# Row-tile dispatch in plain fp32, expert weights loaded inside the batch loop, routing of batch 2 moved

## The chip, the cores and the metric

The kernel runs on one core of one Trainium2 chip. The metric is device time in microseconds (us), median of three runs. The engines are TensorE (PE, with its weight load as PEld), VectorE (DVE), ScalarE (ACT), GpSimd (POOL) and SyncE (SP, which issues most transfers).

## The reference

Four batches of 512 rows go through a token mixing (1024 to 256 features), a neighbourhood attention with a residual, and a routed expert layer with a residual. Only the last part is changed:

```python
# h: (4, 512, 256); 32 experts x 4 sets = 128 slots; groups of 32 consecutive rows
grouped = layernorm(h).reshape(B, 16, 32, 256)
logits = einsum('bgtd,des->bgtes', grouped, controller) + tie
perm = (logits == max(logits, over t))          # one row of each group per slot
dispatched = einsum('bgtd,bgtes->bgesd', grouped, perm)
inner = relu(einsum('bgesd,desf->bgesf', dispatched, f1) + bias)
intermediate = einsum('bgesf,esfd->bgesd', inner, f2)
out = h + einsum('bgesd,bgtes->bgtd', intermediate, perm)
```

Everything is float32. Each slot of each group picks one of the group's 32 rows ("dispatch"), passes it through its own small two-layer network, and the result is added back to that row.

## The kernel before, in words

A batch is four tiles of 128 rows, the whole input 16 tiles. The program is written out by hand, engine by engine, with semaphores; each of the eight PSUM banks has a numbered list of jobs, `filled[k]` counts what PE finished in bank k and `copied[k]` what was taken out, and `room(k, job)` makes PE wait until the bank is free. A loop over b = 0, 1, 2 (L587) does the attention of batch b beside the token mixing of batch b+1. The attention of batch 3 and the expert layer follow it as straight code.

The routing of a batch is `turn_xn2` (8 transposes of the normalised rows, copied by ACT as a high part and by DVE as the rest), `route` (6 products into one bank), and on DVE `route_ties`, `route_max` and `route_pick`, which leaves `permT`. `turn_perms` and `keep_perms` turn it back into `perm_rows`.

Dispatch of a tile t (L636) contracts over all 128 rows of the tile, which hold four groups. So that the groups don't mix, `spread_perm` (DVE, L1108, for one tile POOL, L1438) writes a 128 x 512 operand with the permutation of each group in its own columns and zeros elsewhere. The products are in fp32r, so `row_parts` (POOL, L1384 and L1386) first splits each tile of rows into a high and a low part. A tile takes four products of 512 columns. The operands are double buffered four tiles deep (`spread(t)`, `x_cur_high`, `x_cur_low`). ACT copies the banks to `dispT` (L954), DVE the last two.

Four rounds of experts follow: `expand` (L694, first layer, 64 products of 64 columns in tiles of 32 output rows), `contract` (L713, second layer, row tiles of 64), copies to `interT`, and a last stage that turns the results and adds them to the rows. SP issues the loads of the first-layer weights: `f1_early` (rounds 0 and 1) in the loop, `f1_late` (rounds 2 and 3) at L355 after the routing of batch 3, and of the second-layer weights `f2_sb` at L353, once the last product of the attention has read `v_bd`, whose place they take.

At the end of the loop for b = 2, DVE runs four `spread_perm`, then the value rows 0 and 1, `second_norm`, then value rows 2 and 3. POOL runs four `row_parts` ahead of the power (L1374) that gives `second_norm` its factor.

Of the kernel before, what the change touches and what calls it, by code (L numbers as in the profile page):

```python
# [26 lines left out]
P = 128  # L27
# [6 lines left out]
BLK = 16  # L34
# [36 lines left out]
def build(nc, x, w_taps, w_sum, qkv_w, qkv_b, rpb, proj_w, proj_b, controller, f1, f_bias, f2, ties, out):  # L71
# [7 lines left out]
    with ExitStack() as ctx:  # L79
# [45 lines left out]
        perm_more = place("perm_more", 2, 4, P, dt=F32R)  # L125
# [17 lines left out]
        gmax = place("gmax", SEQ // GROUP)  # L143

# [14 lines left out]
        at[0] = x_cur_from = phase_start  # L159
        x_cur_high, x_cur_low = (place(f"x_cur_{n}", 4, C, dt=F32R) for n in ("high", "low"))  # L160
        perm_bd = place("perm_bd", 2, 4, P, dt=F32R)
        x_cur_end = at[0]
# [9 lines left out]
        f1_late = place("f1_late", 2, 2, GROUP, FF)  # L172
        innerT = place("innerT", SLOTS, NG)
        interT = (place("interT_a", NG, EXPERTS), interT_b)
        at[0] = x_cur_from
        mixed = place("mixed", 2, 4, C)
        y_sb = place("y_sb", 4, C)
        assert at[0] <= x_cur_end
# [16 lines left out]
        x_high_done = sem("x_high_done")  # L195
# [13 lines left out]
        cur_ready, perm_turned, perm_made = sem("cur_ready"), sem("perm_turned"), sem("perm_made")  # L209
        f1_loaded = [sem(f"f1_loaded{i}") for i in range(4)]  # L210
        f2_loaded = sem("f2_loaded")
# [23 lines left out]
        END0, END1, END2, END3 = XN_TURN[0] + 1, XN_TURN[1] + 1, L2 + 3, L3 + 2  # L235
# [7 lines left out]
        def spread(t):  # L243
            return (perm_bd if t % 4 < 2 else perm_more)[:, t % 2, :, :]

        def dispatch_bank(t, half):
            return (6 if t % 2 or t == 0 else 4) + half

        def dispatch_job(t, half):
            if t % 2 or t == 0:  # L250
                return LW + (t + 1) // 2
            return LW + (2 if half else 4) + t // 2 - 1

        ENDW = [dispatch_job(NT - 2, half) + 1 for half in range(2)] + [dispatch_job(NT - 1, half) + 1 for half in range(2)]
        MIX0 = [END0, END1, END2, END3, ENDW[0] + 2, ENDW[1] + 2, ENDW[2], ENDW[3]]
        COMB0 = [n + jobs for n, jobs in zip(MIX0, (6, 6, 5, 5, 0, 0, 5, 5))]


        @block.sync
        def _(sp):  # L260
# [7 lines left out]
            def spread_kv(b, jw, j3, first):  # L268
# [14 lines left out]
                for part, blks in enumerate((slice(0, NBLK // 2 - 1), slice(NBLK // 2 - 1, NBLK))):  # L283

                    sp.wait_ge(v_written[part], 16 * (b + 1))
                    for g in range(4):
                        windows = bass.AP(v_scratch.tensor, BLK * blks.start * C + 64 * g,
                                          [[C, KEYS], [BLK * C, blks.stop - blks.start], [1, 64]])
                        sp.dma_start(v_bd[32 * g:32 * g + 32, blks, g, :, :].rearrange("p n a c -> p n (a c)"), windows).then_inc(v_spread[part], 16)
# [52 lines left out]
            def load_f1(f1_sb, rounds):  # L342
                for rnd in rounds:
                    for k in range(2):
                        sp.dma_start(f1_sb[:, rnd % 2, k, :, :].rearrange("p e f -> p (e f)"),
                                     f1_d[:, k, GROUP * FF * rnd:GROUP * FF * (rnd + 1)]).then_inc(f1_loaded[rnd], 16)
# [1125 lines left out]
```

## Time and profile before

| | |
|---|---|
| median of 3 runs | 258.34 us (258.33 to 258.57) |
| the profiled execution | 257.98 us, of which the span of its instructions is 256.2 us |
| granted TensorE clock | 0.999 of full speed |
| PE matmul / PEld / DVE / ACT / POOL busy | 241.0 / 208.3 / 179.7 / 124.7 / 80.6 us |
| code blocks fetched for PE | 25, 0.41 MB |

Times of single rows are counted from the first instruction. The loop for b = 2 ends near 162 us, the attention of batch 3 near 182 us, dispatch near 201 us, the experts near 227 us.

### The profile page before, as it was taken

What the parts mean: (1) busy time and instruction counts of PE and PEld (TensorE: products, weight loads), DVE (VectorE), ACT (ScalarE), POOL (GpSimd) and SP (SyncE); (2) the same over time, 40 slices, a digit from 0 to 9 for tenths busy, and PEclk for the clock granted to TensorE, in tenths of its full rate; (3) what the DMA queues carried; (4) which work ended last, traced back from release to release, by engine and by line L of the source; (5) the groups of instructions that cost most, each with busy time, mean ns of one, the idle gap of its engine ahead of it and who ended that gap; (6) DMA issues with size and microseconds to landing.
All of it is one profiled execution on the core that took longest, in us unless ns stands there. A gap on an engine that the chain in (4) does not pass through costs nothing.

```text
span 256.2 us, 7666 instructions
## 1 busy us (share of the span) xinstructions
PE 241.0 (94%) x3160; PEld 208.3 (81%) x3160; DVE 179.7 (70%) x401; ACT 124.7 (49%) x245; POOL 80.6 (31%) x99
## 2 busy tenths in 40 slices
PE   7899899999999999999999999999888688989995
PEld 7899689997888998888899798878666588976662
DVE  3656726688758687948778779897996355666773
ACT  5543653446442445552435556275787344553331
POOL 8802401314511123530131387282898000000000
PEclk9999999999999999999999999999999999999999
DMA  6934959720059631026800804935999700002222
GB/s 203 347 57 113 297 171 189 239 85 3 0 125 190 182 118 48 4 44 175 114 3 0 301 31 86 192 59 108 189 194 198 298 5 3 5 0 83 84 84 82
DMA packets 35895, 30.17 MB, mean 118 GB/s; under 512 B 21286, under 2 KB 31766, under 8 KB 35862
## 3 DMA queue, kind: packets, MB, share of 16 engines
q1 hardware_dynamic: 33558, 29.15, 46.2%
q10 hardware_dynamic: 2304, 0.55, 1.1%
q8 instruction: 25, 0.41, 0.7%
q14 instruction: 8, 0.07, 0.1%
HBM read 23.28 MB, written 4.35 MB: 108 GB/s over the span
## 4 chain that ended last, share of the span: by engine, by line
PE 81%; DVE 10%; issue 3%; POOL 3%; ACT 2%; ACTq 0%; POOLq 0%; DVEq 0%
PE bank L385 24%; PE bank L375 19%; PE bank L713 6%; PE bank L484 5%; PE bank L466 4%; PE bank L742 4%; PE bank L550 3%; PE bank L694 3%; PE bank L644 3%; PE bank L645 2%; PE bank L498 2%; PE bank L519 1%; PE bank L391 1%; PE bank L524 1%; PE bank L521 1%
## 5 line engine op out<-in xcount | busy, mean ns | idle before, releaser
L1392 POOL TENSOR_TENSOR score<-score,row_max 128x512 f32<-128x512 f32 x16 | 16.8, 1049 | 67.9 <-DVE row_max L1064 67.9
L1010 DVE TENSOR_TENSOR xT_low<-bank,xT_high 128x512 fp32r<-128x512 f32 x32 | 20.6, 685 | 16.3 <-ACT xT_high L784 16.2
L784 ACT CAST xT_high<-bank 128x512 fp32r<-128x512 f32 x32 | 17.4, 596 | 18.7 <-PE bank L375 18.7
L805 ACT COPY h<-bank 128x256 f32<-128x256 f32 x16 | 6.0, 373 | 25.1 <-DVE stat L1020 25.1
L375 PE MATMUL bank<-ident,x_sb 128*128 128x128 f32 x128 | 17.0, 275 | 0.5 <-ACT f_biasT L780 0.4
L954 ACT COPY dispT<-bank 128x512 f32<-128x512 f32 x30 | 15.6, 606 | 3.8 <-PE bank L645 3.7
L780 ACT COPY mixed<-bank 128x512 f32<-128x512 f32 x16 | 9.4, 586 | 15.4 <-PE bank L375 15.4
L1342 DVE COPY mixed<-bank 128x512 f32<-128x512 f32 x16 | 11.1, 692 | 7.9 <-PE bank L375 7.8
L375 PE MATMUL bank<-ident,interT_a 128*128 128x128 f32 x64 | 15.6, 285 | 0.9 <-DVE interT_b L762 0.9
L466 PE MATMUL bank<-k_bd,q_eo 128*32 128x128 f32 x512 | 15.6, 274 | 0.0
L375 PEld LDWEIGHTS bank<-ident,x_sb 128*128 128x128 f32 x128 | 14.1, 141 | 1.8 <-issue 1.6
L713 PE MATMUL bank<-inner_bd,f_sb 64*128 64x128 f32 x256 | 15.1, 274 | 0.0
L466 PEld LDWEIGHTS bank<-k_bd,q_eo 128*32 128x32 f32 x512 | 13.5, 110 | 1.7 <-issue 1.7
L375 PE MATMUL bank<-ident,interT_b 128*128 128x128 f32 x64 | 14.8, 273 | 0.0
L713 PEld LDWEIGHTS bank<-inner_bd,f_sb 64*128 64x128 f32 x256 | 14.5, 188 | 0.3
L375 PEld LDWEIGHTS bank<-ident,interT_a 128*128 128x128 f32 x64 | 9.0, 140 | 6.8 <-issue 5.8
L1386 POOL TENSOR_TENSOR x_cur_low<-xn,x_cur_high 128x256 fp32r<-128x256 f32 x16 | 14.1, 880 | 1.3
L385 PE MATMUL bank<-w_tok_high,xT_high 128*128 128x256 f32 x96 | 14.3, 291 | 0.0
L1399 POOL TENSOR_TENSOR att<-att,row_inv 128x256 f32<-128x256 f32 x12 | 7.5, 622 | 21.2 <-DVE att L1076 21.2
L817 ACT ACTIVATE q_eo<-bank,q_bias,q_scale 128x512 f32<-128x512 f32 x16 | 11.2, 775 | 5.3 <-PE bank L385 3.5
L385 PE MATMUL bank<-w_tok_low,xT_high 128*128 128x256 f32 x96 | 13.5, 283 | 0.0
L385 PE MATMUL bank<-w_tok_high,xT_low 128*128 128x256 f32 x96 | 13.5, 283 | 0.0
(172 smaller groups left out, 633.8 us busy)
## 6 DMA issues: line engine op xcount, KB each, us to landing
x_sb<-x SPq DMA_DIRECT2D x16, 512.0 KB, 5.9
f_sb<-L_ffn_f SPq DMA_DIRECT2D x16, 256.0 KB, 10.3
v_bd<-v_scratch SPq DMA_DIRECT2D x16, 136.0 KB, 4.2
v_scratch<-v_sb SPq DMA_DIRECT2D x8, 256.0 KB, 2.2
f_early<-L_ffn_f SPq DMA_DIRECT2D x4, 512.0 KB, 5.3
f_late<-L_ffn_f SPq DMA_DIRECT2D x4, 512.0 KB, 11.4
out<-y_sb SPq DMA_DIRECT2D x16, 128.0 KB, 1.7
v_bd<-v_scratch SPq DMA_DIRECT2D x16, 120.0 KB, 3.0
```

Of the source, the lines that this page charges most:

```text
L375: last = nc.tensor.transpose(bank[i][0:m, n:n + k], s, ident[0:k, 0:k])
L385: last = nc.tensor.matmul(out, lhs, rhs, start=(n == 0), stop=(n == len(passes) - 1))
L466: last = nc.tensor.matmul(bank[4 + t][32 * c:32 * c + 32, n * P:(n + 1) * P], q_eo[:, half, blk, :, :].rearrange("p a q -> p (a q)"), k_bd ...
L484: last = nc.tensor.matmul(bank[4 + t][32 * c:32 * c + 32, n * P:(n + 1) * P], probT[:, t % 2, n, 32 * c:32 * c + 32], v_bd[:, blk, :, half ...
L713: last = nc.tensor.matmul(bank[s][:, at_col:at_col + P], f2_sb[rows, q, half * P:(half + 1) * P], inner_bd[rows, q, :, :].rearrange("p a g ...
L784: nc.scalar.copy(dst, bank[i][:, :]).then_inc(high_done[i] if done is None else done, 1)
L817: last = nc.scalar.activation(q_eo[:, half, :, a, :], bank[4 + half].rearrange("p (n q) -> p n q", q=BLK), ACT.Identity, bias=q_bias[:, ha ...
L954: nc.scalar.copy(dispT[:, half, :, 4 * t:4 * t + 4], bank[k].rearrange("p (c e) -> p e c", c=4)).then_inc(copied[k], 1)
L1010: nc.vector.tensor_tensor(dst, bank[i][:, :], high_part.bitcast(F32), ALU.subtract).then_inc(copied[i], 1)
L1342: nc.vector.tensor_copy(flat(mixed[:, k, 2:4, :]), bank[4 * k + 1][:, :]).then_inc(copied[4 * k + 1], 1)
L1386: nc.gpsimd.tensor_tensor(x_cur_low[:, t % 4, :], xn2[:, t, :], x_cur_high[:, t % 4, :].bitcast(F32), ALU.subtract).then_inc(cur_ready, 1)
L1392: nc.gpsimd.tensor_tensor(rows, rows, row_max[:, t, :].unsqueeze(2).broadcast_to([P, 16, KEYS]), ALU.subtract).then_inc(shifted, 1)
```

## The change

- Dispatch works on (batch, half of the 256 features), eight of them. Each has 16 products: for each tile of the batch and each group of 32 rows, a product on a row tile of 32 in plain fp32, 128 output rows by 128 columns. The group's number picks the bank, so the four groups of a tile go to four banks. No spread operand and no high and low parts are made: `spread_perm` (16) and `row_parts` (16) are gone. The copies are 32 as before, 21 on ACT and 11 on DVE. The order of groups in `dispT` is (group in tile, batch, tile).
- No dispatch lies between the score turns and values of batch 3 (before: tile 0). Its first one comes after the last output projection.
- `route(2)` moves from ahead of batch 3's attention to behind it, together with the first dispatch; DVE takes its ties and maximum right after the last normalisation.
- `f1_late` is issued by SP together with `f1_early` in the loop for b = 2 (its last part has memory of its own, `f1_last`).
- `f2_sb` is loaded by 32 transfers of 128 KB in the order of the rounds, with a semaphore for each round, and not by 16 of 256 KB.
- In the loop for b = 2, `second_norm` comes ahead of all four value rows. Two of the eight transfers that spread the last batch's values are issued by ACT.
- Round 0 of `expand` runs all products of the first half of the features, then those of the second, and waits for the dispatches of each half apart.

```diff
+        ROW_BANKS = ((4, 5, 6, 7), (4, 5, 6, 7), (0, 1, 4, 5), (6, 7, 3, 0), (1, 4, 5, 6), (7, 3, 0, 1), (4, 5, 6, 2), (7, 3, 0, 1))
...
-            load_f1(f1_early, (0, 1))
+            for rnd in range(4):
+                for k in range(2):
+                    sp.dma_start(flat(f1_part(rnd, k)), f1_d[:, k, GROUP * FF * rnd:GROUP * FF * (rnd + 1)]).then_inc(f1_loaded[rnd], 16)
             spread_kv(3, jw + 1, j3 + 8, False)
             sp.wait_ge(filled[5], LW + 2)
-            for j in range(4):
-                for q4 in range(4):
-                    sp.dma_start(f2_sb[32 * j:32 * j + 32, q4:SLOTS:4, :],
-                                 f2_d.rearrange("(g j q a f) d -> j a q f g d", j=2, q=4, a=2, g=8)[j // 2, j % 2, q4]).then_inc(f2_loaded, 16)
-            sp.wait_ge(copied[3], L3 + 2)
-            load_f1(f1_late, (2, 3))
+            for rnd in range(4):
+                for g in (2 * rnd, 2 * rnd + 1):
+                    for j in range(4):
+                        sp.dma_start(f2_sb[32 * j:32 * j + 32, 4 * g:4 * g + 4, :],
+                                     f2_d.rearrange("(g j q a f) d -> j a g f q d", j=2, q=4, a=2, g=8)[j // 2, j % 2, g]).then_inc(f2_loaded[rnd], 16)
...
-            def dispatch(t):
...
-                    nc.tensor.matmul(bank[k][:, :], x_cur_high[:, t % 4, cols], spread(t), start=True, stop=False)
-                    nc.tensor.matmul(bank[k][:, :], x_cur_low[:, t % 4, cols], spread(t),
-                                     start=False, stop=True).then_inc(filled[k], 1)
+            def dispatch(i):
+                b, half = i // 2, i % 2
+                pe.wait_ge(xn2_ready, 4 * (b + 1))
...
+                for c in range(4):
+                    room(*row_tile(i, c))
+                for t in range(TILES):
+                    for c in range(4):
+                        k, rows = row_tile(i, c)[0], slice(32 * c, 32 * c + 32)
+                        last = nc.tensor.matmul(bank[k][:, t * P:(t + 1) * P], xn2[rows, 4 * b + t, half * P:(half + 1) * P],
+                                                perm_rows(b)[rows, t * P:(t + 1) * P], start=True, stop=True, tile_position=(32 * c, 0))
+                        if t == TILES - 1:
+                            last.then_inc(filled[k], 1)
...
+            dispatch(0)
+            route(2, after(PREP, L01), *ROUTE2)
+            turn_xn2(3, XN_TURN)
             dispatch(1)
+            route(3, after(XN_TURN, 1), *ROUTE3)
+            turn_perms(2, *PERM2)
             dispatch(2)
             dispatch(3)
             dispatch(4)
+            turn_perms(3, *PERM3)
             dispatch(5)
             dispatch(6)
+            dispatch(7)
```

## Rows read from the trace of the kernel before

**Rows 1.** The page, part 1: busy time, share of the span, instructions.
```profile
PE 241.0 (94%) x3160; PEld 208.3 (81%) x3160; DVE 179.7 (70%) x401; ACT 124.7 (49%) x245; POOL 80.6 (31%) x99
```
**Rows 2.** Windows: stretch, busy us of PE, PEld, DVE, ACT, POOL, clock, DMA.
```profile
183.00:201.20 18.20, 14.93 (x72) 11.03 (x74) 14.25 (x21) 13.89 (x27) 13.80 (x21) 1.00 1.13 223
```
**Rows 3.** The chain that ended last, in order of time: start, us, what.
```profile
155.42 1.41 DVE perm_bd L1108 x2
156.83 1.20 DVE perm_more L1108 x2
158.03 0.47 issue
...
199.61 0.23 PE bank L644
...
200.10 0.70 DVE dispT L1321
...
203.99 1.83 issue
```
**Rows 4.** Timeline of POOL and DVE at the loop's end, b = 0 and 2.
```profile
71.49 1.02 POOL L1374 TENSOR_TENSOR rstd<-var_eps,minus_half 128x4 f32<-128x4 f32 x1 [3.32 <-DVE var_eps L1029]
...
159.17 1.37 DVE L1035 TENSOR_SCALAR xn<-h,mean_var,rstd 128x256 f32<-128x256 f32 x4
```
**Rows 5.** Timeline of PE, attention of batch 3.
```profile
167.67 0.66 PE L375 MATMUL bank<-ident,score 128*128 128x128 f32 x4 [0.34 <-ACT score L794]
...
169.19 1.08 PE L498 MATMUL bank<-v_bd,probT 128*32 128x128 f32 x32
```
**Rows 6.** Timeline of PE, transposes, expert rounds and their gaps.
```profile
182.52 1.09 PE L375 MATMUL bank<-ident,xn 128*128 128x128 f32 x8 [0.70 <-DVE xn L1268]
...
201.15 2.84 PE L694 MATMUL bank<-dispT,f_early 128*32 128x64 f32 x186 [1.09 <-DVE dispT L1321]
205.81 1.21 PE L694 MATMUL bank<-dispT,f_early 128*32 128x64 f32 x70 [1.83 <-issue]
206.95 3.84 PE L713 MATMUL bank<-inner_bd,f_sb 64*128 64x128 f32 x64
210.72 1.88 PE L694 MATMUL bank<-dispT,f_late 128*32 128x64 f32 x119
213.32 0.33 PE L694 MATMUL bank<-dispT,f_late 128*32 128x64 f32 x9 [0.72 <-issue]
```
**Rows 7.** Timeline of DVE, last normalisation and routing.
```profile
181.01 1.46 DVE L1268 TENSOR_SCALAR xn<-h,mean_var,rstd 128x256 f32<-128x256 f32 x4
...
185.64 1.28 DVE L1010 TENSOR_TENSOR xnT_low<-bank,xnT_high 128x512 fp32r<-128x512 f32 x2
...
190.32 0.69 DVE L1131 TENSOR_TENSOR permT<-bank,gmax 128x512 f32<-128x512 f32 x1
```
**Rows 8.** Timeline of ACT, copies of dispatched rows.
```profile
187.05 2.06 ACT L954 COPY dispT<-bank 128x512 f32<-128x512 f32 x4
```
**Rows 9.** Timeline of SP, issues of transfers.
```profile
140.73 1.78 SPq L345 DMA_DIRECT2D f_early<-L_ffn_f  x4
153.69 3.23 SPq L273 DMA_DIRECT2D k_bd<-kT  x4
...
174.90 12.44 SPq L353 DMA_DIRECT2D f_sb<-L_ffn_f  x16
```
**Rows 10.** Windows with the DMA share and GB/s, two weight loads.
```profile
143.00:147.00 4.00, 4.00 (x90) 3.23 (x78) 3.73 (x12) 2.18 (x5) 2.04 (x3) 1.00 0.99 383
177.00:187.00 10.00, 8.92 (x49) 6.93 (x48) 9.68 (x28) 6.88 (x14) 6.36 (x10) 1.00 1.16 193
```
**Rows 11.** The page, part 3: code fetched over queue 8, packets, MB, share.
```profile
q8 instruction: 25, 0.41, 0.7%
```
**Rows 12.** Queue 8 in windows 147:148, 194.4:195, 203.4:204: packets, MB, share.
```profile
q8 instruction: 1, 0.02, 6.3%
q8 instruction: 1, 0.02, 14.9%
q8 instruction: 1, 0.02, 11.5%
```

More of the change, by code:

```diff
@@ L143, in build @@
         gmax = place("gmax", SEQ // GROUP)
+        f1_last = place("f1_last", GROUP, FF)
         at[0] = xn2_from
@@ L156, in build @@
         assert at[0] <= phase_start - 128
[L159 to L162, printed above, removed]
+        at[0] = phase_start
+        f1_late = place("f1_late", 3, GROUP, FF)
+        at[0] = phase_start
+        mixed = place("mixed", 2, 4, C)
+        y_sb = place("y_sb", 4, C)
         f1_early_from = at[0]
@@ L282, in spread_kv @@
                     sp.wait_ge(pads_zeroed, 16)
-                for part, blks in enumerate((slice(0, NBLK // 2 - 1), slice(NBLK // 2 - 1, NBLK))):
+                for part in range(2):
                     sp.wait_ge(v_written[part], 16 * (b + 1))
[L286 to L289, printed above, removed]
+                    for g in range(2 if b == BATCH - 1 and part == 0 else 4):
+                        spread_values(sp, part, g)
             sp.dma_start(w_sum_sb[:, :, :], w_sum.rearrange("(o p) i -> p o i", p=P)).then_inc(tok_w_loaded, 16)
@@ L729, in turn_mixed @@
                     i = 4 * (t % 2) + a
-                    turn4(i, COMB0[i] + t // 2, [interT[half][:, 4 * t + c, :] for c in (2 * a, 2 * a + 1) for half in range(2)])
+                    turn4(i, COMB0[i] + t // 2, [interT[half][:, 16 * c + t, :] for c in (2 * a, 2 * a + 1) for half in range(2)])
             for s in range(8):
@@ L765, in tile_of, with take_dispatched @@
             return tensor[:, bass.ds(n, 1), :].rearrange("p a c -> p (a c)")
-        def perm_rows(b):
-            store = h1 if b < 2 else xn
-            return store[:, 2 * (b % 2):2 * (b % 2) + 2, :].rearrange("p t c -> p (t c)")
-        def flat(ap):
-            return ap.rearrange("p a b -> p (a b)")
+        def take_dispatched(eng, copy, i, rows):
+            b, half = i // 2, i % 2
+            for c in rows:
+                k, job = row_tile(i, c)
+                eng.wait_ge(filled[k], job + 1)
+                copy(dispT[:, half, :, 16 * c + 4 * b:16 * c + 4 * b + 4], bank[k].rearrange("p (t e) -> p e t", t=TILES)).then_inc(copied[k], 1)
         @block.scalar
@@ L949, in _ @@
                 take_xn(ja + 3 if b < 2 else L01 - 1)
-            def take_dispatched(t):
-                for half in range(2 if t < NT - 2 else 1):
-                    k = dispatch_bank(t, half)
-                    act.wait_ge(filled[k], dispatch_job(t, half) + 1)
-                    nc.scalar.copy(dispT[:, half, :, 4 * t:4 * t + 4], bank[k].rearrange("p (c e) -> p e c", c=4)).then_inc(copied[k], 1)
+            act.wait_ge(v_written[0], 16 * BATCH)
+            for g in (2, 3):
+                spread_values(nc.scalar, 0, g)
             exps(3, 0)
@@ L1434, in _ @@
                 shift(3, t)
-            pool.wait_ge(xn2_ready, 8)
-            row_parts(4)
-            pool.wait_ge(copied[1], PREP[1] + PERM_TURN + 1)
-            nc.gpsimd.tensor_tensor(spread(4), perm_rows(1)[:, 0:P].unsqueeze(1).broadcast_to([P, 4, P]),
-                                    quarter[:, :].unsqueeze(2).broadcast_to([P, 4, P]), ALU.mult).then_inc(perm_made, 1)
             for t in range(TILES):
```

196 lines of the change are left out of this document (76 added, 120 removed).

## The prediction

> **What bounds the kernel now.** I began with the page: PE is busy 94% of the span [rows 1], so gains come from PE's products or from the places where it waits. The windows show where that is: between the last normalisation and the experts, 18.2 us long, PE is busy 14.9 us, DVE 14.3 and POOL 13.8 [rows 2]; three engines share the bound, since each tile needs a spread operand from DVE and split rows from POOL. The chain of waits then names two stretches that the change touches: four spread operands on DVE at the end of the loop (2.61 us and a hand-over of 0.47 us), and dispatch itself up to the last copy on DVE, followed by a stall of 1.83 us inside the first expert products, in which PE waits for no semaphore [rows 3]. The timelines give the price of each instruction, and the DMA views tell what the stall is. Times below are on the clock of the profiled execution before; "arrives" is when the same event comes after the change.
>
> **Step 1, the loop's end.** The chain loses 3.08 us of spreading [rows 3], but `second_norm` now stands in its place. DVE's statistics end at 155.42; POOL, free of its eight row splits, takes 1.02 us for the power [rows 4] (batch 0, where nothing lies ahead of it), DVE 1.37 us for the normalisation [rows 4]: with hand-overs 158.1 against 158.50 for the first value row [rows 3]. Since the normalisation no longer parts the value rows, the transposes follow the products directly. Gain 0.4 us.
>
> **Step 2, attention of batch 3.** Dispatch of tile 0 sits on PE between the second turn of scores (167.67) and the first values (169.19) [rows 5], four products of 0.23 us [rows 3]. Without it and the route ahead of the turns, values can start when ACT has copied the first turned probabilities, about 167.9 with step 1. Followed through the order of ACT and DVE this keeps 0.9 us of a possible 1.1, because row sums and exponentials then end last. Steps 1 and 2 together: 1.3 us, so the last normalisation ends at 181.2 and not at 182.47 [rows 7].
>
> **Step 3, dispatch.** Before, from 182.47 to the experts' first product at 201.15 [rows 6] it takes 18.7 us. The new product (32 rows, 128 by 128 columns, fp32) is in no row. Nearest are column tiles of 32, 16 products of 128 columns in 1.01 to 1.08 us (two records each, x32) [rows 5], and row tiles of 64, 32 products in 3.77 to 3.84 us, 118 ns each [rows 6]. If four tiles run beside each other as four columns do, a dispatch is 1.0 us; if row tiles stay at two beside each other, 16 x 118 ns = 1.9 us. In the rows of 64, neighbouring tiles start together and a pair takes as long as four column tiles; I take 1.0 us and keep 1.9 as the bound. So eight dispatches are 8 us of PE for 14.6 before (64 products at 0.23 us [rows 3]).
> The order then gives: transposes of batch 3 at 181.25 (1.09 us [rows 6]); ACT's high parts and DVE's 1.28 us of low parts [rows 7] to 183.8; `route(3)` 1.5 us to 185.4; ties, maximum and pick on DVE, three of the length of the pick's 0.69 us [rows 7], to 187.5, hidden behind dispatches 2 to 4. Dispatches 0, 1 and `route(2)` lie in the gaps ahead of 185.4. From there: turns of permutations 0.4, dispatch 2 to 186.8, dispatch 3 waits for the copy of bank 0 (ACT, 2.06 us for four, so 0.7 us until the first [rows 8]) and ends at 188.5, dispatch 4 again a copy later at 190.3, the turns of batch 3, dispatch 5 to 192.1, 6 to 193.2, 7 after two copies of 5 to 194.5. The experts start at 194.8 and wait 0.3 us in the middle for the second half. 18.7 becomes 13.9: with the 0.3 us, a gain of 4.5 us. POOL has no part in it any more. That PE waits for bank copies, not for operands, is what limits it.
>
> **Step 4, code.** 6320 matmul and weight-load records [rows 1] (3160 of each) over 25 fetches [rows 11] is a block of some 253 instructions, 16 KB. The stall at 203.99 ends 2 us after the fetch seen in the window 203.4:204 [rows 12]; the next stall, 0.72 us [rows 6], comes 506 instructions later (70 + 64 + 119 products, two records each): two blocks. In the first expert products 186 products in 2.84 us [rows 6] eat a block in 1.9 us, and a fetch needs about 3.8 us from entering the block before, so every boundary inside them costs up to 1.9 us. Dispatch grows from 128 records to 512, 1.5 blocks more. Counted from the stall at 203.99, the boundary that was there lies before the change's experts, near the end of dispatch 7, and two more fall into rounds 0 and 1: one some 230 instructions in, one at the very end. I price the first at 0.9, the second at 1.9 us: 2.8 us for 1.8 before, a loss of 1.0 us. Bounds: nothing (2 us better) and 3.8 us (2 us worse).
> The Trainium skill, "Runtime: NRT & Kernel Launch", section Instruction fetch mechanics, says that crossing a block is mostly hidden. By that rule the term would be 0 and not -1.0; the row with 1.83 us speaks against it here.
>
> **Step 5, loads.** `f1_late` in the loop: the four early transfers take 142 to 148 at 383 GB/s [rows 9, 10]; eight end near 153.6, just as `k_bd` is issued (153.69 [rows 9]), which is read at 161. Cover 2 us or more, cost 0; if the rate is lower, up to 0.5 us. A code block asked for in these 12 us may come late; PE needs it at 156. At most 1 us. The load itself is needed after the change: the third round comes before 205, when the old one would have landed. `f2_sb` by rounds starts 1.3 us earlier; 4.2 MB at 193 GB/s [rows 10] are 22 us, to about 197. Its first quarter is there at 181. The two transfers on ACT (0.7 us each) lie in ACT's idle time ahead of the exponentials: 0. Copies, contraction and last stage keep their size: 0.
>
> **Sum.** 0.4 + 0.9 + 4.5 - 1.0 = 4.8 us off 257.98 us is 253.2 us for the profiled execution; the median of the runs is 0.36 us above it: 253.5 us.
>
> **Rivals.**
> A. *The code for dispatch 7 comes late (ends on the other side).* Fetches seem to stand behind data queued before them: none is seen from 133.8 to the end of the early weights' load, then one in 147:148; none while `f2_sb` loads from 176 until 194.4:195; one in 203.4:204, just as the late weights have landed [rows 10, 12]. After the change a block is asked for near 189.5, when all of `f2_sb` is queued, and is needed at 193.9. It costs nothing if the queue is empty by 191.5. At 193 GB/s it empties at 197 and the block is there at 199.4: 5.5 us late, of which 0.2 come back at the next boundaries. 253.5 + 5.3 = 258.8 us, slower by 0.2%. For it: the three fetches. Against it: the new transfers go to the four groups of 32 partitions in turn, which may be quicker (the limit then is 0.47 us an issue, 280 GB/s, done at 190). Chance 0.15 for the full delay, 0.22 for a part of it (rate about 225 GB/s, 2 us late, 255.4 us).
> The Trainium skill, "DMA: Bandwidth & Descriptors", section Queues, rings and completion order, has each engine go round its queues packet by packet. By that rule this delay would not exist, and the sum above would stand.
> B. *Row tiles run two at a time.* 0.9 us more on each dispatch; the copy waits and a part of the code stalls hide behind it, and the experts' first rounds end near 205.8 for 206.95 before: 257.2 us. Chance 0.08.
> C. *Code boundaries cost nothing new.* If they fall better, or the prefetch gets ahead in the slower dispatch, 2 us come back: 251.5 us. Chance 0.13.
>
> **Numbers.** The forecast has 0.42. Its own range, for hand-overs and placing of blocks, is 252.3 to 254.8. The range for 8 in 10 reaches from 251.3 (C) to 258.0 (partial delay and B) and leaves out the full delay. A difference under 0.2% (0.5 us) can't be told from none here. Faster by more: 0.42 + 0.22 + 0.13 and most of B, less what errors in the small steps take, 0.80; the full delay ends at the border, so same 0.11, slower 0.09.
>
> **What the profile after would show.** Step 1: value rows start near 158.1, before the turn at 160.1. Step 2: last normalisation ends at 181.2. Step 3: x32 groups of 1.0 us in dispatch (1.9 is B), gaps of 0.7 us ended by ACT or DVE copies. Step 4: one or two gaps "issue" inside the first two expert rounds. A: an "issue" gap of several us ahead of the experts, with a code fetch at the end of the weights' load. What would make me wrong most: that gap, or a bank chain that I followed wrongly in dispatches 3 to 7.

## The result and the profile after

The changed kernel takes 256.53 us (median of 8 executions, 255.37 to 258.84), the kernel before 258.28 us beside it: ratio 0.993, 95% interval 0.991 to 0.996, so 1.7 us faster (1.1 to 2.3). Two later repeats, on two chips, gave 0.992 (0.989 to 0.995) and 0.995 (0.993 to 0.998). The forecast was 4.8 us. The profiled execution takes 256.52 us with a span of 254.6; 256.2 before, so 1.6 us less.

The page after, parts 1 to 3: busy time, the clock in 40 slices, code.

```profile
PE 236.4 (93%) x3352; PEld 206.0 (81%) x3352; DVE 174.0 (68%) x395; ACT 120.7 (47%) x237; POOL 58.1 (23%) x66
...
PEclk9999999999999999999999999999999799999999
...
q8 instruction: 27, 0.44, 0.8%
```

Against [rows 1, 11] every engine does less and TensorE has 192 records of matmul more, with two code fetches more. There is one slice with a lower clock.

Two words for what follows. A *record* is one matmul of the trace; a product in plain fp32 has two, and each has a weight load beside it. Where this text counts TensorE's products ("the last 8 products", "117 products"), it counts records, as the x of a row does. A *block* is the piece of TensorE's code that one fetch over queue 8 brings.

The timeline of TensorE after (start, duration, line, what, what ended the idle time before it); it answers to [rows 5, 6].

```profile
160.55 1.03 PE L376 MATMUL bank<-ident,xn 128*128 128x128 f32 x8
...
188.50 1.17 PE L651 MATMUL bank<-h,xn 32*128 32x128 f32 x32 [0.75 <-ACT dispT L783]
190.38 1.17 PE L651 MATMUL bank<-xn,xn 32*128 32x128 f32 x32 [0.72 <-ACT dispT L783]
...
192.38 2.09 PE L651 MATMUL bank<-xn,xn 32*128 32x128 f32 x64 [0.24 <-DVE dispT L783]
195.02 0.95 PE L651 MATMUL bank<-xn,xn 32*128 32x128 f32 x24 [0.55 <-DVE dispT L783]
197.39 0.81 PE L651 MATMUL bank<-xn,xn 32*128 32x128 f32 x8 [1.41 <-issue]
198.13 3.04 PE L704 MATMUL bank<-dispT,f_early 128*32 128x64 f32 x117
201.42 2.02 PE L704 MATMUL bank<-dispT,f_early 128*32 128x64 f32 x127 [0.25 <-issue]
204.97 0.42 PE L704 MATMUL bank<-dispT,f_early 128*32 128x64 f32 x12 [1.53 <-issue]
205.31 3.84 PE L723 MATMUL bank<-inner_bd,f_sb 64*128 64x128 f32 x64
```

Read from the bottom: the second expert round ends at 205.31 for 206.95 [rows 6], and the 1.6 us that stand there are all that the end has. The experts start at 198.13 for 201.15, so 3.0 us were there and 1.4 were lost again in the two rounds (7.18 us for 5.80). "Issue" is a gap in which TensorE waits for nothing that the profile shows. One of 1.41 us lies inside dispatch 7, so the experts start late. Inside the two rounds there are 0.25 and 1.53 us, together no more than the 1.83 us of before. What the rounds lose in this execution is the pace of the products themselves: 117 take 3.04 us here, where 186 took 2.84 us [rows 6]. The control below shows the same rounds without that slow stretch.

VectorE's last normalisation, beside [rows 7]:

```profile
180.45 1.38 DVE L1261 TENSOR_SCALAR xn<-h,mean_var,rstd 128x256 f32<-128x256 f32 x4
```

The issues of SyncE, beside [rows 9]:

```profile
141.27 1.79 SPq L350 DMA_DIRECT2D f_early<-L_ffn_f  x4
...
174.34 16.34 SPq L356 DMA_DIRECT2D f_sb<-L_ffn_f  x32
```

The normalisation ends at 181.83, 0.64 us earlier than before. But this execution was already 0.54 us behind when the first weights are issued (141.27 for 140.73), ahead of all that the change moves; counted from that issue, the loop's end and the attention gave 1.2 us.

That 1.2 us is not what every execution gets. With route(2) and the first dispatch gone from the attention, TensorE idles 1.04 and then 0.66 us ahead of the first two score turns (166.25 and 167.57). Before, it went on with the products of route(2):

```profile
165.24 0.73 PE L385 MATMUL bank<-xnT_high,ctl_high 128*128 128x512 f32 x2
```

The first values in the profile after, and in a second trace of the same program (the repeat "e14" below) with its window (busy PE, PEld, DVE, ACT, POOL, clock, DMA share, GB/s):

```profile
166.25 0.66 PE L376 MATMUL bank<-ident,score 128*128 128x128 f32 x4 [1.04 <-ACT score L804]
...
168.16 1.08 PE L499 MATMUL bank<-v_bd,probT 128*32 128x128 f32 x32
```

```profile
168.02 1.93 PE L499 MATMUL bank<-v_bd,probT 128*32 128x128 f32 x32
```

```profile
168.00:170.00 2.00, 2.00 (x34) 1.48 (x34) 1.93 (x6) 1.72 (x3) 1.08 (x2) 0.51 0.28 35
```

In the second one the granted clock falls to 0.50, the 1.2 GHz level, at 168 and stays there until about 171. Its last normalisation ends 41.63 us after the first weights' issue, against 41.74 before and 40.56 in the profile after, so nearly all of the 1.2 us is gone. Seven of the 16 traces with this part of the changed program have the fall at this place, neither of the two traces of the old one has. That the idle time causes it is not shown, since no run gave TensorE its products back there.

A window of the same kind shows what follows the pause in dispatch 7 in the profile after:

```profile
197.40:200.50 3.10, 3.10 (x100) 2.88 (x103) 1.29 (x2) 1.07 (x2) 0.00 (x0) 0.50 0.02 5
```

TensorE stood still for 1.4 us, and for the next 3.1 us its granted clock is 0.50.

The DMA view of queue 8, the code (packets, MB, share), in 181:182 and in 194.4:195. Between 182 and 194.4 there is none, only the weights:

```profile
q8 instruction: 1, 0.02, 8.5%
q8 instruction: 1, 0.02, 13.8%
```

```profile
DMA packets 2913, 2.66 MB, mean 214 GB/s; under 512 B 321, under 2 KB 2913, under 8 KB 2913
```

The gaps lie at block boundaries. The 8 + 117 products and their weight loads are 250 instructions, the 127 behind the next gap 254; I take a block as 256, an estimate, with TensorE's waits as the rest. (The kernel with half the expert products, below, has 512 records and loads fewer and two fetches fewer, which agrees.) 256 instructions ahead of the pause is the start of dispatch 4, at 190.38. If the next block is asked for about then, it comes 4.2 us later, at about 194.6, as the last of `f2_sb` lands; products go on 2.8 us after that.

### The profile page after: what moved, and what is told of

The parts are those of the page before. It is cut to its first block, busy times and chain, and to the rows that moved or that the text cites. A ratio compares the mean times of both kernels' runs of the same rounds, so it can differ in the third digit from the quotient of the medians.

```text
span 254.6 us, 8017 instructions
## 1 busy us (share of the span) xinstructions
PE 236.4 (93%) x3352; PEld 206.0 (81%) x3352; DVE 174.0 (68%) x395; ACT 120.7 (47%) x237; POOL 58.1 (23%) x66
## 4 chain that ended last, share of the span: by engine, by line
PE 73%; SPq 9%; DVE 6%; DMA 4%; issue 4%; ACT 1%; POOL 0%; DVEq 0%
PE bank L386 23%; PE bank L376 19%; PE bank L723 6%; SPq L321 5%; PE bank L485 5%; PE bank L467 4%; PE bank L704 4%; PE bank L752 4%; DMA f_bias_sb<-L_ffn_bias 4%; PE bank L651 3%; PE bank L499 2%; SPq L274 1%; PE bank L521 1%; PE bank L526 1%; PE bank L523 1%
## 5 line engine op out<-in xcount | busy, mean ns | idle before, releaser
L783 ACT COPY dispT<-bank 128x512 f32<-128x512 f32 x21 | 10.9, 595 | 7.3 <-PE bank L651 7.3
L1062 DVE TENSOR_TENSOR v_sb<-bank,v_bias 128x256 f32<-128x256 f32 x16 | 6.6, 423 | 10.3 <-PE bank L386 10.3
L485 PE MATMUL bank<-v_bd,probT 128*32 128x128 f32 x384 | 13.0, 276 | 0.0
## 6 DMA issues: line engine op xcount, KB each, us to landing
v_scratch<-v_sb SPq DMA_DIRECT2D x8, 256.0 KB, 2.2
```

What stands on the lines that cost most here:

```text
L485: last = nc.tensor.matmul(bank[4 + t][32 * c:32 * c + 32, n * P:(n + 1) * P], probT[:, t % 2, n, 32 * c:32 * c + 32], v_bd[:, blk, :, half ...
L783: copy(dispT[:, half, :, 16 * c + 4 * b:16 * c + 4 * b + 4], bank[k].rearrange("p (t e) -> p e t", t=TILES)).then_inc(copied[k], 1)
```

## The experiments

The kernels of a section ran on one chip, with the kernel before among them. All ratios are to the kernel before. The changed kernel itself ran again only in the first and the last section, so in the two between, a difference to it goes through these ratios.

### Is it the queued weights?

**f2 split.** The last two rounds of `f2_sb` are issued behind the second expert round.

```diff
             for rnd in range(4):
+                if rnd == 2:
+                    sp.wait_ge(filled[5], ROW_END[5] + 1)
                 for g in (2 * rnd, 2 * rnd + 1):
```

> Edit: the last two rounds of the f2 weights are issued only when the second expert round is done. Theory L (a code block comes late behind the queued weights): the first half of f2 has landed by 185, the fetch that was seen at 194.62 comes near 191.5, the pause ahead of the last 8 products of dispatch is gone, the clock stays at 1.00, the experts start near 196.7 and not at 198.13. The two boundaries behind it still cost 3.7 us each from one to the next: 195.7, 199.5, 203.2, so 1.8 us are gained on the changed kernel: about 254.7 us. Rival P (the pause belongs to the place of the block boundary in quick code, whatever is in the queue): the pause stays, and the time is that of the changed kernel within 0.3 us. Rival S (the weights are short of time): PE waits for f2 in the third contraction, slower by 1 us or more.

**f2 as before.** 16 transfers, one group of 32 partitions after the other.

```diff
-            for rnd in range(4):
-                for g in (2 * rnd, 2 * rnd + 1):
-                    for j in range(4):
-                        sp.dma_start(f2_sb[32 * j:32 * j + 32, 4 * g:4 * g + 4, :], ...
+            for j in range(4):
+                for q4 in range(4):
+                    sp.dma_start(f2_sb[32 * j:32 * j + 32, q4:SLOTS:4, :], ...
```

> Edit: the f2 weights in the order of the kernel before (16 transfers, one group of 32 partitions after the other, waited for all at once). Theory L: at 193 GB/s they land at about 196.5 instead of 194.6, the code fetch comes then, dispatch's last products and the experts come 2 us later, 258.5 us. Rival P: no difference to the changed kernel beyond 0.3 us.

**Boundaries moved.** 64 instructions that only hold waits already met, at the start of TensorE's program.

```diff
+                for _ in range(128):          # two to an instruction
+                    pe.wait_ge(ident_zero, 1)
                 pe.wait_ge(ident_ready, 1)
```

> Edit: 64 more instructions that wait for nothing at the start of TensorE's program, so that every block boundary falls 64 instructions earlier in the work. Theory L: the fetch still comes only at 194.6 with the end of the weights; the pause begins near 194.3 instead of 195.7 and is 3.1 us long instead of 1.68, the later boundaries fall 64 instructions earlier too, and the time is that of the changed kernel, plus 0 to 0.5 us. Rival P (a block takes 3.7 us from entering the block before, whatever is in the queue): no pause in dispatch, boundaries at 194.3, 198.1, 201.9, end of the second expert round near 202.6 instead of 205.3, about 253.8 us. The stall moves by 64 instructions in either theory; if it stays 8 products before the end of dispatch, it is no code block at all.

**Control.**

> The changed kernel again, unaltered, as the control for the others. It should stand near 0.993 of the kernel before, with the same gaps: 1.4 us named issue ahead of the last 8 products of dispatch, a granted clock of 0.50 from 197.4 to 200.5, and 1.5 us named issue 12 products before the end of the second expert round.

Timeline of TensorE, control (its clock stays at 1.00 throughout):

```profile
199.44 0.98 PE L704 MATMUL bank<-dispT,f_early 128*32 128x64 f32 x53 [0.40 <-DVE dispT L783]
201.36 2.02 PE L704 MATMUL bank<-dispT,f_early 128*32 128x64 f32 x127 [0.95 <-issue]
...
205.18 0.42 PE L704 MATMUL bank<-dispT,f_early 128*32 128x64 f32 x12 [1.80 <-issue]
```

Measured: control 256.45 us, 0.992 (0.989 to 0.995); split 257.04 us, 0.995 (0.991 to 0.998); f2 as before 259.17 us, 1.003 (1.000 to 1.006); moved 261.75 us, 1.013 (1.009 to 1.017).

Timeline of TensorE, f2 split:

```profile
195.09 1.21 PE L653 MATMUL bank<-xn,xn 32*128 32x128 f32 x32 [0.55 <-DVE dispT L785]
196.50 1.10 PE L706 MATMUL bank<-dispT,f_early 128*32 128x64 f32 x64 [0.20 <-issue]
...
199.99 2.02 PE L706 MATMUL bank<-dispT,f_early 128*32 128x64 f32 x127 [1.22 <-issue]
204.09 0.42 PE L706 MATMUL bank<-dispT,f_early 128*32 128x64 f32 x12 [2.08 <-issue]
```

The same, f2 as before:

```profile
199.41 0.51 PE L650 MATMUL bank<-xn,xn 32*128 32x128 f32 x8 [1.54 <-issue]
199.86 1.10 PE L703 MATMUL bank<-dispT,f_early 128*32 128x64 f32 x64
```

And with the boundaries moved:

```profile
203.47 1.67 PE L706 MATMUL bank<-dispT,f_early 128*32 128x64 f32 x85 [0.39 <-issue]
...
210.32 0.86 PE L706 MATMUL bank<-dispT,f_early 128*32 128x64 f32 x44 [1.83 <-issue]
```

What follows. Split: the pause in dispatch 7 is gone and the experts start at 196.50, as theory L had it (196.7). But the fetch comes at 193.3 and not at 191.5, although no weights are moving then: 2.8 us after dispatch 4 starts is this block's own time here, and of the 4.2 us in the changed kernel 1.4 us go with the queue. With f2 as before the experts start at 199.86, and the kernel is 2.7 us slower than the control, where L had 2: L again, P falls. Part of this is a second gap, 1.33 us in dispatch 4, behind a fetch at 188.5. Moved: the gap that came after 117 products comes after 85, and the 12 products behind the last one are 44. Both are 32 products, 64 instructions: the gaps sit at fixed places of the program and belong to the code. The 64 instructions put TensorE's first product 6.4 us later (7.90 for 1.52), 0.1 us each, so the time of this kernel says nothing more. Nor did L's longer pause in dispatch come (3.1 us forecast, 0.39 us ahead of the experts measured): the load no longer met the code at the same point.

But L also promised 1.8 us for the split, and there is no gain in the time. In its trace the next gaps have grown: 1.22 and 2.08 us for 0.95 and 1.80 in the control, and one in the fourth round to 1.69 us (0.47 in the control, 0.75 in the profile after). The last one repeats the first pause: the second half of the weights is being moved then, with no such load in the changed kernel (5 GB/s in the same window).

```profile
210.00:216.00 6.00, 5.67 (x190) 5.29 (x179) 3.85 (x6) 2.95 (x5) 0.00 (x0) 1.00 0.84 185
```

### Depth of the queue, and boundaries moved for nothing

**Short queue.** `f2_sb` in pairs of transfers, a pair only when the one two before it has landed.

```diff
+                        pair = 2 * g + j // 2
+                        if j % 2 == 0 and pair >= 2:
+                            sp.wait_ge(f2_loaded[(pair - 2) % 4], 32 * ((pair - 2) // 4 + 1))
                         sp.dma_start(f2_sb[32 * j:32 * j + 32, 4 * g:4 * g + 4, :], ...
```

> Edit: f2 goes out in pairs of transfers, each pair only when the one two before it has landed, so that at most 4 transfers (0.5 MB, 2.3 us at 225 GB/s) are queued; the load lasts longer, to about 200, and is still going on when the code is asked for at 190.4. Theory Q (the fetch waits for the transfers queued ahead of it): it comes by 193, the pause ahead of the last 8 products is gone, the experts start at 196.5. Rival B (the fetch is slow as long as the weights are being moved, however short their queue): it comes after 194.6, the pause stays. In both the time may still be 256.5, if later boundaries give back what is gained.

**Fillers.** 55 instructions that wait for nothing, in seven places where TensorE idles anyway; first with the split, then alone.

```diff
+            for _ in range(22):
+                pe.wait_ge(ident_zero, 1)
             turn_probs(3, 0, L01)
...
+            for _ in range(16):
+                pe.wait_ge(ident_zero, 1)
             dispatch(3)
```

> Edit: the last two f2 rounds issued behind the second expert round, and 55 instructions that wait for nothing put into seven gaps in which TensorE idles anyway (before it waits for scores, norms and bank copies, 164.9 to 190.3), so that block boundaries fall 55 instructions earlier in the work. Theory F (from dispatch to the last contraction TensorE gets one block of code of 256 instructions per 3.7 to 4.2 us, and what sets the end is when that row of blocks begins): the block that now begins 8 products before the end of dispatch 7 begins in dispatch 6, at 193.9 for 195.8; the gap in the first expert round is gone, the next comes at 200 and lasts 1.8 us, the second round ends near 202.5, and if nothing is given back at the boundary in the fourth expert round the time is 254.7 us. Rival G: the later boundaries give it back, and the time is 256.5. If the filler instructions are not hidden, it is up to 5 us slower.

> Edit: the 55 filler instructions alone, f2 as in the changed kernel. Theory Q (the fetch waits until the weights queued before it have been moved): the block asked for near 188.5 has 4 to 5 us of weights ahead of it and comes at 193 or later, so the pause in dispatch begins near 193.9 and ends by 195.5 to 197.4; the time is between 255.0 and 256.5 us. Theory without a queue: as in the kernel with the split f2, 254.7 us.

**Old place of the normalisation.**

```diff
-                if b == 2:
-                    second_norm(2)
...
-                if b < 2:
-                    second_norm(b)
+                second_norm(b)
```

> Edit: the normalisation of batch 2 goes back between the second and the third value row, nothing else. By step 1 of the prediction the new place is worth something: value rows follow each other and the transposes come at once; then this is 0 to 0.4 us slower than the changed kernel. Rival: in the old place the two value rows (0.85 us) run while GpSimd works at its power (1.02 us), in the new one VectorE waits for it; then the loop's last value row ends 0.8 us earlier, and the kernel is up to 0.8 us faster.

Measured: short queue 256.44 us, 0.993 (0.991 to 0.996); fillers with split 257.31 us, 0.996 (0.993 to 0.998); fillers alone 255.73 us, 0.991 (0.988 to 0.994); normalisation 256.75 us, 0.995 (0.993 to 0.997).

Short queue, windows as above: the weights come at 164 GB/s for 214 and are still coming.

```profile
187.00:193.50 6.50, 4.80 (x113) 3.98 (x115) 4.49 (x7) 4.79 (x10) 0.00 (x0) 1.00 0.62 164
```

Its queue 8 in 192.4:193, with no code in 191.2:192.4, and its timeline:

```profile
q8 instruction: 1, 0.02, 14.2%
```

```profile
197.26 1.10 PE L707 MATMUL bank<-dispT,f_early 128*32 128x64 f32 x64 [0.23 <-issue]
...
201.03 2.02 PE L707 MATMUL bank<-dispT,f_early 128*32 128x64 f32 x127 [1.50 <-issue]
204.85 0.42 PE L707 MATMUL bank<-dispT,f_early 128*32 128x64 f32 x12 [1.80 <-issue]
```

Dispatch 4 starts 0.83 us later than in the changed kernel, at 191.2: this execution had the low clock in the attention (0.50 in 168:170), and the last normalisation ends at 182.66 for 181.83. The code comes at 192.7, 1.5 us later, for 4.2 us in the changed kernel, while weights are being moved in both. So the fetch does not wait for the load as a whole. The short queue also leaves the DMA engines less busy (share 0.62 for 1.14), which could be the reason as well; the fillers below speak for the queue. The experts start 14.6 us behind the normalisation, for 16.3 in the profile after and 16.0 in both repeats of the changed kernel: the late code cost 1.4 us, and the low clock behind the pause 0.3 us more in that one execution. The medians show no gain, as with the split: the first two rounds now take 8.1 us for 7.2 (7.6 in the control). In the traces the way from the normalisation's end to the end of the span is 72.0 us for 72.6 to 72.8.

The fillers are a mixed result. With the queue full they bring the fetch to 193.4 and the pause down to 1.19 us, as Q had it. That fetch comes in the middle of the load, at its full rate (window 193.30:193.60 of this run, and queue 8 in it):

```profile
193.30:193.60 0.30, 0.30 (x17) 0.30 (x17) 0.23 (x1) 0.30 (x2) 0.00 (x0) 1.00 1.36 239
```

```profile
q8 instruction: 1, 0.02, 28.2%
```

A block asked for earlier has less ahead of it and comes earlier, though the load goes on until about 195: this speaks for the queue ahead of the fetch, and against a rival by which busy engines slow it down. With the split the fillers failed: I expected no gap in the first round, and got 1.89 us. The block was entered earlier, beside dispatch 7's wait, but its successor was fetched only at 198.8, with nothing queued. So entering a block is not all that starts the next fetch; what does is open.

With the normalisation in its old place the transposes start here (160.55 in the profile after):

```profile
160.11 1.09 PE L376 MATMUL bank<-ident,xn 128*128 128x128 f32 x8 [0.21 <-DVE xn L1044]
```

Counted from the first weights' issue (140.37 here, 141.27 there) that is 19.74 us for 19.28: the new place is worth 0.5 us, the step's 0.4, and the rival (0.8 us the other way) falls. The time can't tell so little.

### Are the experts held by their code?

**Mixed rounds.** The same products; rounds 2 to 4 cut in halves and put between contractions. Copies and activations follow.

```diff
             expand(0)
-            expand(1)
-            for rnd in range(4):
+            expand(1, 0)
+            contract(0, 0)
+            expand(1, 1)
+            contract(1, 0)
+            for rnd in (1, 2):
+                expand(rnd + 1, 0)
                 contract(0, rnd)
+                expand(rnd + 1, 1)
                 contract(1, rnd)
-                if rnd < 2:
-                    expand(rnd + 2)
+            contract(0, 3)
+            contract(1, 3)
```

> Edit: the same products in another order. Rounds 2 to 4 of the expert products are cut in halves of 32 products and put between the contractions, and the copies and activations behind them follow that order. Theory F (what stops TensorE there is code: the expert products use up a block of 256 instructions in 1.95 us, a contraction in 7.8, and a block takes 3.4 to 4.5 us to come): half a round and a contraction are 192 instructions in 2.9 us, so a block lasts 3.9 us; the gaps of 1.75 to 2.02 us in the second round and of 0.69 to 0.97 us in the fourth are gone, those in dispatch and in the first round stay. Gain 2.7 us less up to 0.5 us for new waits: about 254.0 us. Rival G (the time is set elsewhere and is given back): 256.5 us. Rival H: contractions now wait for copies of ScalarE or VectorE, and the gaps only change their cause: 256 us or more.

**Mixed rounds in the kernel before** (the same edit).

> Edit: the kernel before, with its expert rounds mixed in the same way. Theory F: the stall of 1.83 us in its second round shrinks to about 0.9, the one of 0.72 us later goes: 1.0 to 1.7 us faster than before, about 257.0 us. With the mixed order in both kernels the change should be worth more than the 1.9 us of the first comparison: 2.5 to 3.5 us. Rival: code is not what stops it, no gain.

**Mixed rounds and short queue.**

> Edit: mixed rounds and the short queue for f2, no fillers. Theory F: the pause of 1.68 us in dispatch is gone; the boundary in the first expert round comes earlier and lasts up to 0.6 us longer, later ones are hidden; 0.5 to 1.0 us faster than mixed rounds alone, about 253.3 us. Rival G: no difference to mixed rounds alone.

**Mixed rounds, short queue and fillers.**

> Edit: the mixed rounds, the short queue for f2 and the 55 fillers in idle gaps together. Theory F: the pause in dispatch goes too, only the boundary inside the first expert round is left with 1.2 to 2 us; 0.6 to 1.4 us faster than with mixed rounds alone, about 253.0 us. If what the short queue gains is given back whatever follows, it is as fast as mixed rounds alone.

Measured: mixed 256.20 us, 0.993 (0.991 to 0.996); before with mixed rounds 258.31 us, 1.002 (0.998 to 1.005); mixed and short queue 255.97 us, 0.992 (0.989 to 0.994); all three 255.47 us, 0.990 (0.988 to 0.993).

Timeline of TensorE, the kernel before with mixed rounds:

```profile
205.78 0.31 PE L694 MATMUL bank<-dispT,f_early 128*32 128x64 f32 x6 [1.83 <-issue]
206.03 2.06 PE L714 MATMUL bank<-inner_bd,f_sb 64*128 64x128 f32 x32
208.01 1.10 PE L694 MATMUL bank<-dispT,f_early 128*32 128x64 f32 x64
209.04 2.06 PE L714 MATMUL bank<-inner_bd,f_sb 64*128 64x128 f32 x32
```

The changed kernel with mixed rounds, timeline and window:

```profile
199.20 4.79 PE L705 MATMUL bank<-dispT,f_early 128*32 128x64 f32 x192
204.85 2.06 PE L725 MATMUL bank<-inner_bd,f_sb 64*128 64x128 f32 x32 [0.86 <-DVE inner_bd L1323]
```

```profile
199.00:203.50 4.50, 4.37 (x184) 4.01 (x183) 1.65 (x3) 1.07 (x2) 0.00 (x0) 0.62 0.01 4
```

In the three changed kernels the gaps of the second and the fourth round are gone or down to 0.25 us, as theory F had it, and the time isn't better: 256.2, 256.0 and 255.5 us, where F had 254.0, 253.3 and 253.0. In the kernel before only the 0.72 us go. Its 1.83 us stay as they were, where F had them shrink to 0.9, since they lie behind 186 products that follow each other in either order; so its forecast of 257.0 us failed too. Three things took the gain. Alternating costs: a half contraction takes 1.98 us from start to start (206.03 to 208.01) where half of one of 64 products takes 1.89, a half round 1.03 for 0.96; over the whole stage of the kernel before this takes what the missing gap of 0.72 us had given, and the stage ends where it did. Then, in the changed kernel, the contraction waits for its activation (0.86 us), which the gap had hidden: rival H in part. And in this execution the low clock has a price: behind the pause 192 products take 4.79 us where 186 at full clock take 2.84 [rows 6].

### Count of instructions, and repeats

**Half the expert products.** The second half of the sum is left out in all rounds.

```diff
-                for q, k in [(q, k) for k in range(2) for q in range(ROUND)] if rnd == 0 else ...
+                for q, k in [(q, 0) for q in range(ROUND)]:
```

> This kernel leaves out the second half of the sum in all four rounds of the expert products: 128 products of two records fewer, 512 of TensorE's records with their weight loads, two blocks of code. Theory F (the amount of code holds TensorE there): besides the 3.9 us of the products themselves, stalls of 2 us or more go, because a block now reaches further: 5.5 to 6.5 us faster than the changed kernel. Rival (the stalls are a fixed price of the places, or belong to the hand-over between engines): 3.5 to 4.2 us faster.

**Short queue and fillers, rounds not mixed.**

> Edit: the changed kernel with the short queue for f2 and the 55 fillers in idle gaps, expert rounds in their old order. Theory F: no pause in dispatch; the boundary in the first round lasts up to 2 us, the one in the second 1.8 to 2 us, from there on as in the kernel with the fillers alone. 0.3 to 1.0 us faster than the changed kernel, about as fast as with mixed rounds. Rival G: as the changed kernel within 0.3 us.

**Repeats of the changed kernel and of all three edits.**

> The changed kernel unaltered, as the control on this chip: 0.992 to 0.9935 of the kernel before. Some of its executions should show the granted clock at 0.50 for 2 to 4 us behind the pause in dispatch, some not.

> Mixed rounds, short queue and fillers once more, beside the control. If it is better than the changed kernel at all, its ratio to before is 0.988 to 0.991 and the control's 0.992 or more; if both lie within 0.001 of each other, nothing was gained.

Measured: half the products 249.66 us, 0.968 (0.964 to 0.972); short queue and fillers 256.77 us, 0.994 (0.991 to 0.997); changed kernel 257.03 us, 0.995 (0.993 to 0.998); all three edits 256.20 us, 0.993 (0.991 to 0.996).

Timeline of TensorE with half the products:

```profile
198.87 3.43 PE L702 MATMUL bank<-dispT,f_early 128*32 128x64 f32 x116
202.72 0.42 PE L702 MATMUL bank<-dispT,f_early 128*32 128x64 f32 x12 [0.43 <-issue]
```

The changed kernel again ("e14"), timeline and a window behind the pause:

```profile
198.30 0.50 PE L651 MATMUL bank<-xn,xn 32*128 32x128 f32 x8 [1.40 <-issue]
198.75 5.40 PE L704 MATMUL bank<-dispT,f_early 128*32 128x64 f32 x244
205.95 0.42 PE L704 MATMUL bank<-dispT,f_early 128*32 128x64 f32 x12 [1.80 <-issue]
```

```profile
200.00:202.00 2.00, 2.00 (x81) 1.92 (x71) 0.00 (x0) 0.00 (x0) 0.00 (x0) 0.50 0.00 0
```

Half the products save 7.4 us against the changed kernel beside it (6.1 us in the traces, from the normalisation's end: 66.7 for 72.8), where the products themselves are worth 4 x 0.96 = 3.8 us. The rest, 2.3 us or more, are stalls that go with the code: the number of instructions holds TensorE here too, and the rival (3.5 to 4.2 us) falls. The time even went past F's 6.5 us.

The low clock behind the pause was seen in two of three traces of the changed kernel. From the end of the pause to the last 12 products of round 2 it took 7.58 and 7.65 us at the low clock (197.39 to 204.97, 198.30 to 205.95), and 7.70 us in the control, whose clock stayed at 1.00. There it cost nothing, because the next blocks of code were not there sooner. The fall in the attention has no such cover.

All three edits together lie 0.2% below the changed kernel beside it (ratio 0.993 for 0.995), but the intervals overlap. Short queue and fillers alone are no better by the medians (256.77 for 257.03 us, where theory F had 0.3 to 1.0 us). In the traces the way behind the normalisation is 71.2 and 71.8 us with all three edits, for 72.6 to 72.8: up to 1.6 us better there, not shown in the medians. A part of what covers it is the clock. On this chip the mean granted clock was 1.00 in 4 of 12 executions of the changed kernel, with a median of 256.05 us, and 0.987 in 4 others, with 257.78 us. With short queue and fillers it was 1.00 in 5 of 12, with 255.52 us. So at full clock the edits look worth 0.5 us; the choice was made after the fact, and this is a hint and no proof.

## Why the prediction was wrong

The forecast of 253.5 us stood for -4.8 us; -1.7 were measured. The value of 256.5 us lies inside the given range. By number rival B's 257.2 us is nearest, but that is chance: B's mechanism is out, and what happened is rival A in part (255.4 us).

What each part gave in the three traces of the changed kernel, against the trace before (us, rounded; "start" is how much later the first weights are issued):

| | start | steps 1, 2 | step 3 | two rounds | rest | span |
|---|---|---|---|---|---|---|
| forecast | 0 | +1.3 | +4.5 | -1.0 | 0 | +4.8 |
| profile after | -0.5 | +1.2 | +2.4 | -1.4 | 0.0 | +1.6 |
| control | -0.5 | +1.1 | +2.7 | -1.8 | +0.3 | +1.7 |
| e14 | -0.4 | +0.1 | +2.7 | -1.8 | -0.1 | +0.6 |

**Steps 1 and 2** (1.3 us) held where the clock stayed up: 1.2 and 1.1 us, of which step 1 has 0.6 us at the transposes. In e14 it is 0.1 us. Step 2 counted the products that it takes from the attention as pure gain; that TensorE then idles there, and that its clock can fall behind it, was in no step and no rival.. The start lies 0.4 to 0.5 us later in all three; between the other traces it varies by 1.2 us, and its cause is open.

**Step 3** is the one that failed: the gain was 2.4 us and not 4.5. By its own times the experts were to start 13.6 us behind the normalisation (194.8 less 181.2) and wait 0.3 us in their middle; the text takes the 0.3 us off twice, and its sum should have been 4.8. They started after 16.3 us. Two parts. The late code block: 1.4 us, and 0.3 us of low clock behind it in the profile after. This is rival A in part, and by its mechanism. `f2_sb` came at 214 GB/s, not far from the rival's 225; the block was 1.4 us late at the fetch by the split's trace, 2.7 us by the short queue's, and 1.4 us late at the products. The split, the short queue and the fillers show it. The other part is 1.0 us, as 14.6 us in the split and with the short queue tell: the row-tile dispatch was 1.05 to 1.17 us for 1.0, four tiles beside each other as assumed (rival B is out), with copy waits much as foreseen (0.75, 0.72 and 0.55 us for 0.7).

The rule of the Trainium skill that was weighed beside rival A ("DMA: Bandwidth & Descriptors", Queues, rings and completion order: each engine goes round its queues packet by packet) would have no such delay. The 4.2 us to the fetch in 194.4:195, against 1.5 us with the short queue, speak against it here. Rival A's own evidence was weaker than it looked: in the kernel before, the fetch at 194.5 comes while weights still move (202 GB/s in 194:195), and the one at 147.9 comes at 147.8 in the changed kernel too, in the middle of a load that is now twice as long. Both fit a fetch that waits for what lies ahead of it, and not for the end of the load.

**Step 4** had its sign, its two places and their prices right: 0.9 and 1.9 us were forecast, 0.95 and 1.80 us stand in the control, 0.9 us more than the 1.83 us before. The two rounds take 1.8 us more there, because the 0.40 us wait for the second half (booked in step 3) and a little more between the products come on top. But the gaps were priced independent of step 3, and that is what the experiments refute. With the pause ahead of them gone, the same rounds take 2.3 us more (8.1 us), past the bound of 2 us. The working held that a boundary costs up to 1.9 us; where no low clock hid a part of it, it was 0.9 to 2.3 us, with 3.5 to 4.3 us from one block's first products to the next one's (201.42 to 204.97 here, 199.99 to 204.09 with the split). The whole stage is 5 blocks from the last 8 products of dispatch to the gap in the fourth round, 197.39 to 217.30, or 4.0 us a block, about the pace at which code comes. Most of the time won ahead of such a stage is lost in it. By "Runtime: NRT & Kernel Launch", Instruction fetch mechanics, of the Trainium skill a crossing is mostly hidden; the gap of 1.53 us and those moved by 32 products show that here it is not.

**Step 5** held: the eight f1 transfers cost nothing visible and `f2_sb` was in time for every contraction, even at 164 GB/s. Rival C (boundaries cost nothing new) is out.

So of the missing 3.1 us, 2.1 are step 3 in the profile after (late code, its clock, longer products), 0.4 the two rounds, and 0.5 the start, which is the same in the control and not explained. What stays open besides: what besides entering a block starts the next fetch, why it took 2.8 us with nothing queued and 1.5 us with a short queue, and whether products kept in the attention would hold the clock up.

## What to carry to other kernels

Count instructions as well as time: where small products follow each other, set the records of a stretch against the pace at which code came in the trace (here 256 in 3.5 to 4.3 us), and expect nothing from work saved just ahead of a stretch that lies at that pace. A long load that is queued all at once also delays the code behind it; keep its queue short when TensorE will cross a block meanwhile. When work leaves a stretch in which TensorE then waits, look at the granted clock of several executions, and compare them at the same clock before two medians. When a rival is the removal of a cover, price it together with the next stall, not beside it.

## What the runs showed of the hardware

The gaps stand at fixed instruction counts: 64 more instructions at the start moved each by 32 products. An instruction that only holds waits already met cost TensorE 0.1 us (64 of them, 6.4 us). After pauses of 1.4 us ("issue") the granted clock was 0.50 for some 3 us in some executions and stayed at 1.00 in others of the same program, and the same holds behind idle times of 1.04 and 0.66 us in the attention. `f2_sb` came into 32 partitions a transfer at 193 GB/s when transfers of 256 KB went through one group of partitions after another [rows 10], and at 214 when transfers of 128 KB took the four in turn; which of the two differences did it is not shown.
